# Row sums of the attention units: whole score tiles added on Pool in place of gathered TensorE sums

**Profiler page.** How to read it: one execution, slowest core, us unless ns; L and a number is a source line. 1 busy time by engine, 2 the same in 40 slices (tenths; PEclk the granted TensorE clock), 3 DMA queues, 4 the chain that set the end, 5 groups by cost and what they waited for, 6 DMA issues and landing times.

```text
span 2672.8 us, 40764 instructions; the slowest of 8 cores (2669.7 to 2672.8 us)
## 1 busy us (share of the span) xinstructions
PE 2629.3 (98%) x12593; PEld 1174.6 (44%) x12593; DVE 1519.0 (57%) x2257; ACT 1113.1 (42%) x1824; POOL 414.4 (16%) x531
## 2 busy tenths in 40 slices
PE   8999999999999999999999999999999999999999
PEld 3444444444444444444444444444444444444444
DVE  6478449643343746844953964694434437387433
ACT  4332333356677433133233324334666664322311
POOL 4020013111112302101200300230111132030000
PEclk8999999999999999999999999999999999999999
DMA  7835544111001274874794465441100105557544
GB/s 220 241 116 174 184 129 148 32 26 24 17 1 49 93 209 132 245 219 126 227 252 158 134 198 168 119 115 32 32 1 17 25 24 163 173 151 216 186 132 144
DMA packets 75309, 337.76 MB, mean 126 GB/s; under 512 B 8160, under 2 KB 23776, under 8 KB 42336
## 3 DMA queue, kind: packets, MB, share of 16 engines
q1 hardware_dynamic: 60352, 297.07, 37.4%
q0 software_dynamic: 14208, 37.75, 6.4%
q10 hardware_dynamic: 544, 0.32, 0.1%
HBM read 334.85 MB, written 17.04 MB: 132 GB/s over the span
## 4 chain that ended last, share of the span: by engine, by line
PE 94%; DVE 2%; issue 1%; POOL 1%; ACT 1%; DMA 1%; SPq 0%; DVEq 0%; ACTq 0%; POOLq 0%
PE ps L608 33%; PE ps L588 33%; PE ps L681 8%; PE ps L728 5%; PE ps L740 4%; PE ps L677 4%; PE ps L648 3%; PE ps L753 1%; PE ps L756 1%; DMA R<-xT 1%; ACT pb L1004 0%; PE ps L703 0%; PE ps L767 0%; PE ps L521 0%; POOL tC L1366 0%
## 5 line engine op out<-in xcount | busy, mean ns | idle before, releaser
L1134 DVE SCALAR_TENSOR_TENSOR wb<-ev,oddc,xn 128x512 bf16<-128x512 bf16 x976 | 715.6, 798 | 419.6 <-PE ps L588 275.5
L608 PE MATMUL ps<-arena,wb 128*128 128x512 bf16 x4096 | 893.7, 379 | 0.0
L588 PE MATMUL ps<-xn,wb 128*128 128x512 bf16 x4096 | 888.6, 380 | 3.7 <-POOL xn L1385 2.8
L588 PEld LDWEIGHTS ps<-xn,wb 128*128 128x128 bf16 x4096 | 400.9, 98 | 490.4 <-issue 10.5
L608 PEld LDWEIGHTS ps<-arena,wb 128*128 128x128 bf16 x4096 | 400.7, 98 | 483.9 <-issue 1.3
L903 ACT ACTIVATE arena<-ps,small 128x512 bf16<-128x512 f32 x512 | 349.5, 687 | 511.5 <-PE ps L588 511.4
L1004 ACT ACTIVATE pb<-ps,negm 128x512 bf16<-128x512 f32 (+3 forms) x640 | 370.7, 621 | 190.5 <-PE ps L728 187.0
L913 ACT ACTIVATE pb<-ps,b2half 128x512 f32<-128x512 f32 x128 | 87.8, 686 | 510.3 <-PE ps L608 510.1
L681 PE MATMUL ps<-xn,wb 128*128 128x512 bf16 x1024 | 253.4, 382 | 0.9 <-DVE arena L1251 0.6
L728 PE MATMUL ps<-arena 128*128 128x512 bf16 (+3 forms) x640 | 221.0, 349 | 8.6 <-ACT pb L1004 4.8
L740 PE MATMUL ps<-pb,arena 128*128 128x512 bf16 (+3 forms) x640 | 219.9, 347 | 8.0 <-POOL pb L1474 6.8
(11 more groups left out here) (128 smaller groups left out, 1529.6 us busy)
## 6 DMA issues: line engine op xcount, KB each, us to landing
xn<-wall SPq DMA_DIRECT2D x256, 1024.0 KB, 6.4
wb<-wall POOLq DMA_DIRECT2D x16, 1024.0 KB, 9.6
ev<-evd SPq DMA_DIRECT2D x122, 128.0 KB, 7.0
outT<-R POOLq DMA_DIRECT2D x24, 512.0 KB, 8.8
R<-xT SPq DMA_DIRECT2D x16, 512.0 KB, 10.5
R<-xT POOLq DMA_DIRECT2D x16, 512.0 KB, 11.9
outT<-R SPq DMA_DIRECT2D x16, 256.0 KB, 6.8
evd<-sqt ACTq DMA_DIRECT2D x5, 32.0 KB, 1.6
```

The costliest lines, as they stand in the source:

```text
L588: m = pe.matmul(ps[i][:, :], wt[:, cc * 512 + i * 128: cc * 512 + (i + 1) * 128], xsl(st, cc, n0), start=(cc == 0), stop=(cc == CC - 1))
L608: m = pe.matmul(ps[b][:, :], wt[:, k * 128:(k + 1) * 128], h_act(k // 4 + 8 * (k % 4), nh), start=(k == 0), stop=(k == HC - 1))
L1134: i = dve.scalar_tensor_tensor(wb[n % 3][:, cc * 512:(cc + 1) * 512], even_place(n)[:, :], odd[:, i0 * 8 + cc: i0 * 8 + cc + 1], F[half][: ...
```

**Timings so far.**

| | before |
|---|---|
| time, median of 3 | 2675.28 us |
| profiled execution, its time | 2674.45 us |
| span of its slowest core | 2672.8 us |
| TensorE (PE) busy | 2629.3 us, 98% |
| VectorE (DVE) busy | 1519.0 us, 57% |
| ScalarE (ACT) busy | 1113.1 us, 42% |
| Pool busy | 414.4 us, 16%, 531 instructions |

**Task.**

```python
x = x + 0.5 * ffn(layernorm(x))      # two matmuls of 1024 x 4096, GELU between them
x = x + attention(layernorm(x))
x = x + 0.5 * ffn(layernorm(x))

def attention(x):                    # 8 heads of 128
    xn = x / max(l2norm(x), 1e-12) * sqrt(1024) * gamma
    q, k, v = split(xn @ w_qkv.T)
    sim = (q * 128 ** -0.5) @ k.T    # 2048 x 2048 for each head, causal mask
    return (softmax(sim) @ v) @ w_out.T
```

**Change tried.** For blocks 1 and 2, and for block 3 of heads 0 to 6 ("added"), Pool adds the whole tiles below the diagonal into one float32 tile, `rowsum`, which takes the place of the two `ev` tiles. Behind the unit, VectorE splits `rowsum` into `hi` and `lo`, and one `sum` follows: two matmuls with ones for these, and four for the tiles on the diagonal. The first add of a unit waits for the split (`lo`) of the added unit before. An exponential waits for the add and the `pv` of the tile that held its slot. Block 3 of the last head is summed in full matmuls. The quarters, `comb` and `partb` are gone. The halves of projections are distributed over the units in another way, and the first part of the output projection (`p0`) comes after all projections.

```diff
-for _h in range(5, HEADS):
-    LATER += [(kind, _h, nb) for kind in "qk" for nb in range(4)]
-    LATER += [PART0.pop(0) for _ in range((4, 4, 2)[_h - 5])]
-LATER += PART0
-HALVES = [(6, 6, 6, 6)] + [(6, 4, 5, 5)] * 5 + [(6, 5, 5, 2), (3, 3, 8, 8)]
+LATER += [(kind, h, nb) for h in range(5, HEADS) for kind in "qk" for nb in range(4)] + PART0
+HALVES = [(5, 5, 6, 8)] + [(5, 4, 4, 7)] * 2 + [(6, 4, 5, 5)] * 2 + [(5, 4, 4, 7), (5, 4, 4, 5), (3, 3, 8, 8)]
-def gathered(qb):
-    return qb >= 2
+def added(h, qb):
+    return qb in (1, 2) or (qb == 3 and h < HEADS - 1)
 ...
             o.add(("pv", h, qb, kt, gi, ui), 0.25)
             if kt == 1:
                 o.hurry(ui - 1)
-            if kt % 4 == 3:
+            if added(h, qb) and 0 < kt < 4 * qb:
+                o.items.append(("add", h, qb, kt, gi, ui))
+            if kt % 4 == 3 and not added(h, qb):
                 o.add(("sum", h, qb, kt // 4, gi, ui), 0.25)
 ...
-        if gathered(qb):
-            o.items.append(("split", h, qb, ui))
-            o.after(2.5, ("comb", h, qb, ui))
-            o.after(2.5, ("tail", h, qb, ui))
-            o.after(4.5, ("out", h, qb, ui))
+        if added(h, qb):
+            o.after(1.0, ("split", h, qb, ui))
+            o.after(2.9, ("sum", h, qb, qb, gi, ui))
+            o.after(3.0, ("tail", h, qb, ui))
+            o.after(5.0, ("out", h, qb, ui))
 ...
+ADD_OF = {i[4]: i[4] + (i[3] == 0) for i in SCHED if i[0] == "pv" and added(i[1], i[2]) and i[3] < 4 * i[2]}
+LAST_ADD = {i[5]: i[4] for i in SCHED if i[0] == "pv" and added(i[1], i[2]) and i[3] == 4 * i[2] - 1}
 ...  TensorE
+                        if added(h, qb):
+                            pe.wait_ge(g["hi"].sem, g["hi"].at((seq, ui)))
+                            pe.wait_ge(g["lo"].sem, g["lo"].at((seq, ui)))
+                            pe.matmul(ps[5][:, :], onesb[:, :], hi, start=True, stop=False)
+                            pe.matmul(ps[5][:, :], onesb[:, :], lo, start=False, stop=False)
                         for j in range(4):
                             kt = 4 * batch + j
                             w0 = 128 * max(0, kt - 4 * qb)
                             p0 = ((gi - 3 + j) % 8) * 512
-                            if not gathered(qb):
-                                m = pe.matmul(ps[5][:, w0:512], onesb[:, :], pb[:, p0 + w0:p0 + 512], start=(kt == 0),
-                                              stop=(kt == 4 * qb + 3))
-                            else:
-                                m = pe.matmul(ps[5][32 * j:32 * j + 32, w0:512], onesb[:, 0:32],
-                                              pb[:, p0 + w0:p0 + 512], start=(batch == 0), stop=(batch == qb))
+                            m = pe.matmul(ps[5][:, w0:512], onesb[:, :], pb[:, p0 + w0:p0 + 512],
+                                          start=(kt == 0), stop=(kt == 4 * qb + 3))
 ...  ScalarE, ahead of an exponential
                         if gi >= 8:
-                            act.wait_ge(g["rs_mm"].sem, g["rs_mm"].at((seq,) + SUM_OF[gi - 8]))
+                            if gi - 8 in ADD_OF:
+                                act.wait_ge(g["rowacc"].sem, g["rowacc"].at((seq, ADD_OF[gi - 8])))
+                                act.wait_ge(g["pv_mm"].sem, g["pv_mm"].at((seq, gi - 8)))
+                            else:
+                                act.wait_ge(g["rs_mm"].sem, g["rs_mm"].at((seq,) + SUM_OF[gi - 8]))
 ...  VectorE
                     elif what == "split":
                         _, h, qb, ui = item
-                        dve.wait_ge(g["rs_mm"].sem, g["rs_mm"].at((seq, ui, qb)))
-                        dve.tensor_copy(hi, ps[5][:, :]).then_inc(g["hi"].sem, g["hi"].up((seq, ui)))
+                        dve.wait_ge(g["rowacc"].sem, g["rowacc"].at((seq, LAST_ADD[ui])))
+                        if held.get("hi"):
+                            dve.wait_ge(g["rs_mm"].sem, g["rs_mm"].at(held["hi"]))
+                        held["hi"] = (seq, ui, qb)
+                        dve.tensor_copy(hi, rowsum).then_inc(g["hi"].sem, g["hi"].up((seq, ui)))
                         dve.wait_ge(g["hi"].sem, g["hi"].at((seq, ui)))
-                        dve.tensor_sub(lo, ps[5][:, :], hi).then_inc(g["lo"].sem, g["lo"].up((seq, ui)))
+                        dve.tensor_sub(lo, rowsum, hi).then_inc(g["lo"].sem, g["lo"].up((seq, ui)))
 ...  Pool
+                    elif what == "add":
+                        _, h, qb, kt, gi, ui = item
+                        p1, p0 = (gi % 8) * 512, ((gi - 1) % 8) * 512
+                        pool.wait_ge(g["exp"].sem, g["exp"].at((seq, gi)))
+                        if kt == 1:
+                            if held.get("rowsum"):
+                                pool.wait_ge(g["lo"].sem, g["lo"].at(held["rowsum"]))
+                            held["rowsum"] = (seq, ui)
+                            i = pool.tensor_add(rowsum, pb[:, p0:p0 + 512], pb[:, p1:p1 + 512])
+                        else:
+                            pool.wait_ge(g["rowacc"].sem, g["rowacc"].at((seq, gi - 1)))
+                            i = pool.tensor_add(rowsum, rowsum, pb[:, p1:p1 + 512])
+                        i.then_inc(g["rowacc"].sem, g["rowacc"].up((seq, gi)))
```

More of the change, by code:

```diff
@@ L65 @@
     "sq", "musq", "lnv", "rstd", "lt_ev", "odd", "gelu", "w2_ev", "proj_ev", "proj_evd", "nsq", "bnd_mm", "nmask", "nln", "nsqrt", "exp", "b2h",
-    "add", "var", "sub", "xnd", "res", "nmax", "nprod", "nneg", "recip", "hi", "lo", "comb", "take", "oaev", "mask", "tsub", "tok", "lq_ev", "addp", "ope", "resp", "resa", "wbt",
+    "add", "var", "sub", "xnd", "res", "nmax", "nprod", "nneg", "recip", "hi", "lo", "rowacc", "take", "oaev", "mask", "tsub", "tok", "lq_ev", "addp", "ope", "resp", "resa", "wbt",
     "cst", "warm", "mcopy", "subp", "xnp", "sqa", "shi", "slo",
@@ L206, in hurry @@
         self.items += [item for t, item in sorted(self.due, key=lambda d: d[0])
-                       if item[0] in ("comb", "tail") and item[3] == ui]
-        self.due = [d for d in self.due if not (d[1][0] in ("comb", "tail") and d[1][3] == ui)]
+                       if item[0] in ("split", "sum", "tail") and item[-1] == ui]
+        self.due = [d for d in self.due if not (d[1][0] in ("split", "sum", "tail") and d[1][-1] == ui)]
     def add(self, item, time):
@@ L319, in emit @@
         pb = sb("pb", [128, 4096], BF16)
-        ev = [sb(f"ev{i}", [128, 512], BF16) for i in range(2)]
+        evs = sb("evs", [128, 1024], BF16)
+        ev = [evs[:, 512 * i:512 * (i + 1)] for i in range(2)]
+        rowsum = evs[:, :].bitcast(F32)
         tkf = sb("tkf", [128, 128], F32)
@@ L329, in emit @@
         meanf = sb("meanf", [128, 128], F32)
-        partb = sb("partb", [128, 128], BF16)
         tri = sb("tri", [128, 128], BF16)
@@ L441, in even_place @@
         def even_place(n):
-            return ps[even_bank(n)] if even_on_pe(n) else ev[n % 2]
+            return ps[even_bank(n)][:, :] if even_on_pe(n) else ev[n % 2]
         def lt_place(st, seq):
@@ L745, in attn @@
                         _, h, qb, batch, gi, ui = item
-                        if batch == 0:
+                        if ui == len(UNITS) - 1 and batch == qb:
+                            for cc in range(4):
+                                ln_square("f2", seq, 0, cc)
+                        if batch == 0 or added(h, qb):
                             bank_free(5)
+                        if added(h, qb):
[3 more added lines that the diff above has]
+                            pe.matmul(ps[5][:, :], onesb[:, :], lo, start=False, stop=False)
                         for j in range(4):
@@ L971, in attn @@
                         groups += 1
+                    elif what == "sum" and item[3:] == (3, LAST_G[31], 31):
+                        ln_squares("f2", seq, 0, 0, 4)
                     elif what == "tail":
@@ L974, in attn @@
                         rec = tA if ui % 2 == 0 else tB
-                        if ui == len(UNITS) - 1:
-                            ln_squares("f2", seq, 0, 0, 4)
                         if ui >= 2:
                             act.wait_ge(g["oaev"].sem, g["oaev"].at((seq, ui - 2)))
[L979 to L982, removed]
+                        act.wait_ge(g["rs_mm"].sem, g["rs_mm"].at((seq, ui, qb)))
                         act.activation(rec[:, :], ps[5][:, :], AF.Ln).then_inc(g["take"].sem, g["take"].up((seq, ui)))
@@ L1005, in attn @@
                                        bias=negm[:, h:h + 1]).then_inc(g["exp"].sem, g["exp"].up((seq, gi)))
-                held["sqt0"] = held["sqt1"] = [("comb", (seq, 31))]
+                held["sqt0"] = held["sqt1"] = [("rs_mm", (seq, 31, 3))]
                 held["tA"] = [("oaev", (seq, 31))]
@@ L1133, in make @@
                     cc = half * 4 + k
-                    i = dve.scalar_tensor_tensor(wb[n % 3][:, cc * 512:(cc + 1) * 512], even_place(n)[:, :],
```

(4 more changed lines are left out.)

**After the run.** The edit cost 5.6% of the run time.

The change makes the kernel slower: the ratio to the time before is 1.056 (95% interval 1.051 to 1.061), 2825 us against 2675 us. (The median of all four runs, 2920.54 us, holds two in which the cores of one die ran at a lower granted clock; the other two took 2824.81 and 2825.03 us.) The forecast was 2785 us, with a range of 2720 to 2850.

What follows compares the result with a forecast made beforehand. TensorE, 98% busy, was taken to bound attention; despite 33 us of removed matmuls, Pool's adds and waits were to make heads 47 us instead of 39. Eight us for 13 to 14 heads in both sequences, +110, gave 2785 us, range 2720 to 2850.

Steps and rivals of the forecast that it cites:

- Masks queued behind adds: Near a unit's end Pool alternates mask and add, 1.7 us a tile; TensorE needs 0.65, and P·V waits for each mask.
- The first add waits for the split: On Pool, a unit's first add waits until VectorE splits the previous unit's sum, 2 to 3 us into the unit.
- The step that failed: At the handoff between units, only Pool's first add was said to wait for VectorE's split, 2 to 3 us in.
- Eight us a head for 13 to 14 heads: In both sequences' attention, heads with added units take 47 us where it was 39: +110 us in all.
- 33 us from fewer matmuls: On TensorE in attention, removed row-sum matmuls save about 33 us, 1.2%, the most that can be won.
- the third cause: Expectation for narrow adds plus early split: a loss beyond add time and handoff, if the time stays above 2670 us.
- The rival: Pool keeps ahead of masks, adds 1.16 us, split early: most of 33 us stays, 2655 us; within 2% had 0.13.

**Why the prediction was right in direction and too low in size.**

The main cause is the time of Pool's adds, behind which the masks queue that P·V waits for. Beside it stands a late handoff: VectorE splits the row sum only behind the eviction of the next unit's first projection. With all but a unit's first add cut to 64 columns, the changed kernel falls from 2825 to 2722 us (-103). With VectorE's split of the row sum moved to the unit's end and full adds it falls to 2768 us (-57). With both it takes 2675 us, as long as before (ratio 0.9987, 0.9956 to 1.0018). The effects nearly add up: 93 us come from the narrow adds where the split is already early, 48 us from the split where the adds are already narrow. So about two thirds of the loss is the adds' time and one third the handoff. The new distribution of the projections alone, in the kernel before, gained 7 us.

**Masks queued behind adds: right.** The prediction said that Pool alternates mask and add near a unit's end at 1.7 us a tile, while TensorE needs 0.65. The trace shows the alternation, with masks 1.5 to 1.7 us apart (769.69, 771.38, 772.87 us), and P·V waits 87 us for masks where it waited 6.8. An add was shorter than assumed, 1.16 for 1.25 us, and a mask longer, 0.47 for 0.43; a pair took 1.63 for 1.68.

**The first add waits for the split: right.** The forecast was 2 to 3 us into the unit. In third- and fourth-block units the first add starts 2.7 and 3.4 us after the unit's first P·V on average, and the 30 of them wait 106 us for `lo`. In second-block units, whose row-sum tile was split long before, none waits.

**The step that failed: what the handoff costs.** The prediction let only Pool wait for the split, and put the waits of TensorE and ScalarE for it at nothing. But TensorE's row sum stands in the order behind the second P·V of the next unit and waits for the same `lo`, 44 us in all, 1.64 us of it at the unit boundary at 777 us. Exponentials then wait for that sum, since it frees the slots of the four tiles on the diagonal: 173 us on ScalarE, 46 times, where the kernel before has no such wait. Moving the split alone took TensorE's wait to 3 us and the time down by 57 us.

**Eight us a head for 13 to 14 heads: the term that came out too small.** The number of heads was right: head 0 lost half a microsecond in the first sequence and nothing in the second, the other fourteen lost almost 11 us each on average (9 to 13 in the first sequence). The forecast was 47 us a head for 39 before; measured are 50.9 for 40.0. With the split moved to the unit's end these heads take 46.9 us, what the prediction had added up, so the missing four are the handoff's. That the sum then agrees is partly luck, since its units don't: unit by unit these heads took 8.6, 8.1, 14.7 and 19.5 us in the changed kernel, where 6.3, 9, 13.4 and 18.4 were forecast, and 8.4, 8.1, 13.3 and 17.1 with the split moved. The first unit was undersized from the start; it took 7.5 us before the change.

**33 us from fewer matmuls: most of it came, and other waits took it back.** The distances of the matmuls' starts tell, from the first to the last P·V of the two attentions, with the kernel before and the new distribution against the changed kernel with both causes away. The stretches of row-sum matmuls shrink from 93 to 65 us, so 28 of the 33 us are there. All other steps grow from 554 to 590 us: steps between a P·V and its neighbour that are over 0.17 us longer than their columns need number 27 there and 110 here, and cost about 15 and 45 us. Busy times hide part of this, as a wait shows as idle only behind the 0.38 us that a matmul runs: TensorE's busy time is 15 us lower than in the kernel before (2614.1 for 2629.3), its idle time 14 us higher (57.3 for 43.5, span less busy). The largest new wait left is ScalarE's for the row sum, 101 us; TensorE waits 13 us for exponentials, 24 times, where it was 4.8 us and 5 times. That this wait is the third cause is argued from the trace, not shown: no run takes it away.

**The rival**, that Pool keeps ahead of the masks with adds of 1.16 us and an early split, had the add's length right and still lost. With adds of 1.16 us and the split moved to the unit's end the kernel took 2768 us, not 2655, and P·V still waited 77 us for masks: 21 adds and 16 masks a head are 32 us of Pool, but 18 of the adds come in two of the four units, and the order makes each mask wait for the adds before it.

**What to carry to other kernels.**

An engine with enough free time on average can still set the pace: compare its work with the bottleneck's unit by unit, and in the order of its queue, above all where a short operation that the bottleneck waits for stands behind long ones. When a result is handed over between engines, look where the handing instruction stands in its engine's order: behind one eviction of later work, it made three other engines wait. And list everyone who waits for it, not only the first: here the row sum, the next unit's first add, and the exponentials that need the freed slots; a second buffer for one of them gained nothing (2844 us, one run). And when work is taken from the bottleneck, read what the work itself costs before and after: here 28 us were won there and lost again in some eighty short waits.

**What the runs showed of the hardware.**

VectorE and Pool slow each other. `lo`, which reads two tensors in SBUF, takes 0.69 us (median of 46) while Pool waits. With a second row-sum tile, so that Pool adds at the same time, it took 1.45 us (median of the 22 that read the second tile; six of these stood beside masks and took 0.73). The first tile's took 1.45 us beside adds too, so the tile's place isn't the reason. In that run an add took up to 1.42 us, for a median of 1.15, and a mask up to 0.87, for 0.43. The Trainium skill, page "SBUF — State Buffer", section "Who interferes with whom", states that a VectorE instruction with two SBUF inputs contends with a GpSimd instruction that reads SBUF; the trace agrees.

Waits of 1 us can cost TensorE's clock. Around the start of head 4 of the first sequence, the windows of the kernel after show (PE, PEld, DVE, ACT and POOL busy us, PEclk, DMA share, GB/s):

```profile
736.00:739.00 3.00, 1.93 (x9) 0.67 (x7) 0.69 (x1) 0.75 (x2) 3.00 (x5) 1.00 0.01 3
739.00:741.50 2.50, 0.39 (x2) 0.21 (x2) 1.22 (x2) 1.14 (x3) 2.48 (x5) 0.62 0.00 0
741.50:745.50 4.00, 3.92 (x10) 1.48 (x11) 0.00 (x0) 0.00 (x0) 0.98 (x3) 0.50 0.81 133
```

and in its timeline eight matmuls that waited for nothing take twice as long as eight a little later:

```profile
740.08 0.27 PE L743 MATMUL ps<-pb,arena 128*128 128x128 bf16 x1 [1.10 <-POOL pb L1474]
...
741.58 0.58 PE L743 MATMUL ps<-pb,arena 128*128 128x512 bf16 x1 [1.11 <-POOL pb L1474]
741.96 3.62 PE L684 MATMUL ps<-xn,wb 128*128 128x512 bf16 x8
...
748.45 1.89 PE L684 MATMUL ps<-xn,wb 128*128 128x512 bf16 x8
```

While two masks held TensorE for 1.1 us each, the granted clock fell to 0.50, the 1.2 GHz level, and the next 4 us of work ran at it, eight matmuls in 3.62 us where eight took 1.89 later. The mean granted clock was 0.990, against 0.997 before, 0.992 with the split at the unit's end, 0.994 with adds of 64 columns and 0.997 with both. With the two levels, 0.990 is 2% of 2823 us at the lower one; as a matmul there takes twice as long, that is at most 28 us lost, where 0.997 gives 8. So up to 20 of the 150 us are the clock's, by this estimate. They come with the waits: with both causes away the clock is back at 0.997.
